# Graph network kernel: the running sum of x in the aggregation moved from VectorE to GpSimd

## The chip, the cores and the metric

The kernel runs on one core of one Trainium2 chip. The metric is the device time of one execution in microseconds, the median over several runs. The core has TensorE (PE, matmuls), VectorE (DVE), ScalarE (ACT), GpSimd (POOL) and SyncE (SP, which here only issues transfers), and 16 DMA engines that all queues share.

## The reference

10,000 nodes with 512 features each, and 12,500 edges sorted by destination (1,250 random pairs in both directions and one loop per node). Two layers follow each other; only the first statistic and the aggregation matter here:

```
xn  = batchnorm(x, norm1_g, norm1_b)              # mean and variance over all 10,000 nodes
agg = segment_sum(xn[src], dst) / max(deg, 1)
conv_out = relu(agg @ W_conv + b_conv)
h_attn   = linear attention over the first 32 nodes, per head
y   = batchnorm(conv_out + h_attn + x, norm2_g, norm2_b)
x   = layernorm(x + y)
x   = layernorm(x + edge attention of layer 2 (q, kv projections, softmax per destination, output projection))
```

The kernel sums the raw rows of x over the edges, and puts the batch norm into the convolution's weight and bias afterwards. For that it needs, by the end of the aggregation, the sum and the sum of squares of x over all nodes.

## The kernel before

The program has four stages, divided by a barrier of all engines: the aggregation (tensors with the prefix `gather_`), the node stage (`node_`), the projections (`qkv_`) and the edge attention (`attend_`). The change lies in the aggregation, which runs from the start to about 330 us of the span.

The edges are cut into 99 chunks (`CHUNKS`) of 127 edges plus one carried row, and x into 79 tiles (`TILES`) of 128 rows. Each engine has an instruction stream of its own with a loop over n = 0..100, all in the same order of n, and they meet only in semaphores. In round n:

- SP loads the window of chunk n+3 (`load_window`, line 396: the destinations of the chunk, spread over all partitions; ring of 3, so it waits for the compare of chunk n), stores the comparison matrix and the sums of chunk n-1 (`store_same`, `store_agg`), and loads tile n+4 of x (`load_tile`, line 390; ring of 4, so it waits until tile n has been summed, semaphore `x_summed`, and squared).
- POOL gathers the x rows of the edges of chunk n+4 with an indirect DMA (`gather`, line 486; ring of 6, so it waits until chunk n-2 has been multiplied).
- DVE makes for chunk n+1 the 0/1 matrix of equal destinations (`compare`, line 582) and four small 0/1 matrices for counting (`digits`, line 588), then adds tile n of x to `x_sum` (`add`, line 597) and the squares of tile n-1 to `x_sq_sum` (`add_square`, line 605).
- ACT copies the sums of chunk n from PSUM (`evacuate`, line 803) and squares tile n (`square`, line 808).
- PE multiplies the 0/1 matrix of chunk n with the gathered rows (`total`, line 853) and counts degrees (`count`, line 859).

Between the rounds, at numbers written out by hand in the dictionaries called `between`, the engines do other work: splitting four weights (DVE line 615), the linear attention over 32 nodes, and in rounds 80 to 86 the totals of `x_sum` and `x_sq_sum` (`column_totals`, line 944, which waits for all 79 tiles), the batch norm and the folded weight. No tile of x is left after round 79, so rounds 80 to 98 have neither of the two adds.

Of the kernel before, what the change touches and what calls it, by code (L numbers as in the profile page):

```python
# [40 lines left out]
ALU = mybir.AluOpType  # L41
# [71 lines left out]
def staged(total, step, parts):  # L113

    for part, lag in parts:
        near = step.ahead(lag)
        if step.reaches(-lag) and near.within(total):
            part(near)
# [8 lines left out]
def landed(step, semaphores):  # L127

    n = len(semaphores)
    return 16 * (step.j * (step.ring // n) + step.slot // n + 1)  # L130


def at(buffers, step):

    return buffers[step.slot % len(buffers)]


def wait_landed(engine, semaphores, step):
    engine.wait_ge(at(semaphores, step), landed(step, semaphores))
# [14 lines left out]
def wait_before(engine, semaphore, step, distance):  # L154

    if step.reaches(distance):
        engine.wait_ge(semaphore, step.n - distance + 1)


def gnn_program(nc, x, src, dst, g1, b1, g2, b2, w_conv, b_conv, fq, fk, fv, fo, projT,  # L160
# [3 lines left out]
    TILES = -(-N // P)  # L164
# [6 lines left out]
    def rows(step):  # L171
        return LAST_ROWS if isinstance(step.n, int) and step.n == TILES - 1 else P
# [27 lines left out]
    with top:  # L200
# [7 lines left out]
        def sem(name):  # L208
            stage_sems.append(nc.alloc_semaphore(f"{name}_{nc.next_id()}"))
            return stage_sems[-1]  # L210

        def sems(name, n):
            return [sem(f"{name}{i}") for i in range(n)]
# [51 lines left out]
        with ExitStack() as ctx:  # L265
# [4 lines left out]
            def chunk(n):  # L270
                return Step(RING, n // RING, n % RING)

            def tile(n):
                return Step(X_RING, n // X_RING, n % X_RING)
# [45 lines left out]
            xs = [sb(f"xs{i}", [P, D]) for i in range(X_RING)]  # L320
            xsq = [sb(f"xsq{i}", [P, D]) for i in range(2)]
            x_sum, x_sq_sum = sb("x_sum", [P, D]), sb("x_sq_sum", [P, D])
            x_loaded, consts = sems("x_loaded", X_RING), sem("consts")
            x_summed, squared, sq_summed, sum_cleared = sem("x_summed"), sem("squared"), sem("sq_summed"), sem("sum_cleared")
# [62 lines left out]
            with nc.Block() as block:  # L387
# [81 lines left out]
                @block.gpsimd  # L469
                def _(pool):  # L470
                    limit = pool.to_reg(N - 1)
                    pool.memset(ones[:, :], 1.0).then_inc(pad_ready, 1)
                    pool.memset(pads[:, :], -2.0).then_inc(pad_ready, 1)
                    pool.wait_ge(pad_ready, 2)
                    pool.memset(pads[0:1, 0:1], -1.0).then_inc(pad_ready, 1)
                    pool.memset(identity[:, :], 0.0).then_inc(ident_ready, 1)
                    pool.wait_ge(ident_ready, 1)
                    pool.affine_select(out=identity[:, :], in_=identity[:, :], compare_op=ALU.not_equal, fill=1.0,
                                       base=0, pattern=[[-1, P]], channel_multiplier=1).then_inc(ident_ready, 1)
                    pool.iota(places_int[:, :], pattern=[[1, P]], base=0, channel_multiplier=0).then_inc(counters, 1)  # L480
                    pool.iota(place_int[:, :], pattern=[[0, 2]], base=0, channel_multiplier=1).then_inc(counters, 1)
                    pool.iota(chunks_int[:, :], pattern=[[1, CHUNKS]], base=0, channel_multiplier=0).then_inc(counters, 1)
                    pool.memset(v_one[:, :, DH:DH + 1], 1.0).then_inc(f_one, 1)
                    pool.memset(minus_half[:, :], -0.5).then_inc(f_one, 1)

                    def gather(s):
                        wait_before(pool, summed, s, RING)
                        pool.indirect_dma_start(out=xg[s.slot][:, :], out_offset=None, in_=x,  # L488
                                                in_offset=bass.IndirectOffsetOnAxis(ap=edge_index[:, s.n, 0:1], axis=0),
                                                bounds_check=limit, oob_is_err=False).then_inc(gathered[s.slot], 16)  # L490

                    def largest_of_all():
                        pool.wait_ge(f_peak["k"], 1)
                        pool.partition_all_reduce(peak_all[:, :], peak["k"][:, :], R, RMAX).then_inc(f_all, 1)

                    def inverse_root():
                        pool.wait_ge(affine, 4)
                        pool.wait_ge(f_one, 2)
                        pool.tensor_tensor(rstd[:, :], var[:, :], minus_half[:, :], ALU.pow).then_inc(root, 1)

                    pool.wait_ge(rows_cleared, RING)
                    pool.wait_ge(table_step, 10)
                    for n in range(AHEAD):
                        gather(chunk(n))
                    between = {43: largest_of_all, 82: inverse_root}
                    for n in range(CHUNKS + LAG):
                        if n in between:
                            between[n]()
                        staged(CHUNKS, chunk(n), ((gather, AHEAD),))

                    places_limit = pool.to_reg(CHUNKS * P - 1)
                    pool.wait_ge(stores_done, 1)
                    pool.wait_ge(mend_cleared, 1)
                    pool.wait_ge(mend_step, 3)
                    pool.indirect_dma_start(out=mend, out_offset=None, in_=agg_dram,
                                            in_offset=bass.IndirectOffsetOnAxis(ap=mend_index[:, 0:1], axis=0),
                                            bounds_check=places_limit, oob_is_err=False).then_inc(mend_got, 16)
                    pool.wait_ge(part_loaded, 16)
                    pool.wait_ge(mended, 1)
                    pool.indirect_dma_start(out=agg_dram, out_offset=bass.IndirectOffsetOnAxis(ap=mend_index[:, 0:1], axis=0),  # L520
                                            in_=mend, in_offset=None,
                                            bounds_check=places_limit, oob_is_err=False).then_inc(mend_stored, 16)
                    pool.wait_ge(mend_stored, 16)

                @block.vector
                def _(dve):
# [61 lines left out]
                    def digits(s):  # L588
# [4 lines left out]
                        dve.tensor_scalar(at(in_tile, s)[:, 0, :], places[:, 0:TILES], own, None, ALU.is_equal)  # L593
                        dve.tensor_scalar(at(in_tile, s)[:, 1, :], places[:, 0:TILES], own, last_place[:, s.n:s.n + 1], ALU.is_equal, ALU.mult)
                        dve.tensor_scalar(at(in_tile, s)[:, 2, :], places[:, 0:TILES], own, last_chunk[:, s.n:s.n + 1], ALU.is_equal, ALU.mult).then_inc(digits_ready, 1)

                    def add(n):
                        s = tile(n)
                        r = rows(s)
                        wait_landed(dve, x_loaded, s)  # L600
                        if n >= 1:
                            dve.wait_ge(x_summed, n)
                        dve.tensor_tensor(x_sum[0:r, :], x_sum[0:r, :], xs[s.slot][0:r, :], ALU.add).then_inc(x_summed, 1)

                    def add_square(n):
                        r = rows(tile(n))
                        dve.wait_ge(squared, n + 1)
                        if n >= 1:
                            dve.wait_ge(sq_summed, n)
                        dve.tensor_tensor(x_sq_sum[0:r, :], x_sq_sum[0:r, :], xsq[n % 2][0:r, :], ALU.add).then_inc(sq_summed, 1)  # L610
# [158 lines left out]
                    for n in range(CHUNKS + LAG):  # L769
                        if n in between:  # L770
                            between[n]()
                        staged(CHUNKS, chunk(n), ((compare, 1), (digits, 1)))
                        if n < TILES:
                            add(n)
                        if 1 <= n <= TILES:
                            add_square(n - 1)

# [197 lines left out]
        with ExitStack() as ctx:  # L975
# [11 lines left out]
            agg_got, x_loaded, y_stored = sems("agg_got", RING), sems("x_loaded", RING), sems("y_stored", RING)  # L987
            ag_cleared, sum_cleared, favored = sem("ag_cleared"), sem("sum_cleared"), sem("favored")
# [145 lines left out]
        with ExitStack() as ctx:  # L1134
# [30 lines left out]
            y_loaded, x_loaded, consts = sems("y_loaded", 4), sems("x_loaded", 4), sem("consts")  # L1165
# [561 lines left out]
```

## Time and profile before

| | before |
|---|---|
| median of 3 runs | 1896.63 us (1891.0 to 1899.2) |
| the profiled execution | 1891.55 us, its span 1889.8 us |
| busy over the span | PE 1670.3, PEld 1199.7, DVE 1562.9, ACT 852.7, POOL 917.2 us |
| DMA packets | 218135, 433.47 MB, 229 GB/s over the span |
| granted TensorE clock | 0.933 of full speed on the mean |

The span goes from the first to the last instruction. Shares are means over four stages with different limits, so a change in the aggregation is read from the aggregation's part of the trace. In the trace a line number is that of the kernel, buffer numbers are left out of names (`gather_xg` is any of the six), and the idle time before an instruction is put down to what ended it. Of instructions of one engine in a row, the spans of neighbours overlap a little, so their distance from start to start is what each costs.

### The profile page before, as it was taken

The numbers are of one execution on the slowest core, as the hardware profiler recorded it, in microseconds if no ns is written. First come the engines' busy times: TensorE is split into PE (matmuls) and PEld (weight loads), VectorE is DVE, ScalarE is ACT, GpSimd is POOL, SyncE is SP. The second block draws the span as 40 slices with busy tenths as digits, with TensorE's granted clock in tenths as the row PEclk, the third lists the DMA queues.
The fourth block names the chain that finished last, engine by engine and source line by source line (L and its number), as shares of the span: only waits on it lengthen the run. The fifth ranks groups of instructions, "written<-read, shape, count | busy, mean of one in ns | idle before, by whom it ended". The sixth has DMA issues, their size and how long they took to land. (4 is left out here: it accounts for less than half of the span.)

```text
span 1889.8 us, 28645 instructions
## 1 busy us (share of the span) xinstructions
PE 1670.3 (88%) x7231; PEld 1199.7 (63%) x7231; DVE 1562.9 (83%) x3587; ACT 852.7 (45%) x2068; POOL 917.2 (49%) x916
## 2 busy tenths in 40 slices
PE   2577776699999599999999999999589999999995
PEld 1132321488888388888888888888356666666663
DVE  6688885599999788888888888888489999999993
ACT  2334432355555222222222222222158888888885
POOL 3345443333332234444344344343358888888873
PEclk9876677799999799999999999999879999999998
DMA  7999986566665355555555555554468887888871
GB/s 237 322 312 309 339 295 218 174 232 228 233 230 188 134 206 204 205 214 205 205 211 205 207 209 205 209 207 174 178 231 274 271 269 267 270 268 270 270 243 46
DMA packets 218135, 433.47 MB, mean 229 GB/s; under 512 B 27784, under 2 KB 67215, under 8 KB 218068
## 3 DMA queue, kind: packets, MB, share of 16 engines
q1 hardware_dynamic: 167204, 262.83, 39.9%
q0 software_dynamic: 50864, 169.93, 26.7%
q8 instruction: 20, 0.33, 0.1%
q14 instruction: 47, 0.39, 0.1%
HBM read 257.91 MB, written 181.68 MB: 233 GB/s over the span
## 5 line engine op out<-in xcount | busy, mean ns | idle before, releaser
L1297 ACT ACTIVATE qkv_x<-qkv_z,qkv_nmr,qkv_rstd 128x512 f32<-128x512 f32 (+1 forms) x79 | 64.5, 816 | 427.7 <-DVE qkv_nmr L1358 427.7
L857 PE MATMUL bank<-gather_xg,gather_same 128*128 128x512 f32 x198 | 152.2, 865 | 94.7 <-DVE gather_same L586 89.9
L488 POOL DMA_INDIRECT gather_xg<-in_x,kept_edge_index x99 | 129.8, 1311 | 155.0 <-PE bank L857 129.6
L1238 POOL TENSOR_TENSOR qkv_rstd<-qkv_veps,qkv_minus_half 128x1 f32<-128x1 f32 (+1 forms) x79 | 43.4, 549 | 317.9 <-DVE qkv_veps L1353 317.9
L1017 POOL DMA_INDIRECT node_ag<-agg_dram,convolve_node_index x79 | 102.0, 1291 | 165.1 <-ACT node_mean_row L1031 148.0
L806 ACT ACTIVATE gather_agg<-bank 128x512 f32<-128x512 f32 x99 | 59.0, 596 | 185.1 <-DMA agg_dram<-gather_agg 93.7
L857 PEld LDWEIGHTS bank<-gather_xg,gather_same 128*128 128x128 f32 x198 | 40.0, 252 | 151.8 <-DVE gather_same L586 118.2
L1486 POOL DMA_INDIRECT attend_kve<-kv_dram,kept_edge_index x99 | 98.7, 997 | 41.2 <-issue 28.4
L1500 POOL DMA_INDIRECT out_dram<-attend_res,kept_edge_index x99 | 104.8, 1059 | 26.4 <-issue 18.4
L257 PE MATMUL bank<-kept_w_o_hi,attend_hi 128*128 128x512 f32 x396 | 116.3, 416 | 0.0
L1482 POOL DMA_INDIRECT attend_qx<-qx_dram,kept_edge_index x99 | 100.2, 1012 | 31.4 <-issue 31.1
L1621 PE MATMUL bank<-attend_pv_e,attend_same 128*128 128x512 f32 x198 | 112.2, 649 | 0.0
L257 PE MATMUL bank<-kept_w_o_hi,attend_lo 128*128 128x512 f32 x396 | 107.2, 392 | 0.0
L257 PE MATMUL bank<-kept_w_o_lo,attend_hi 128*128 128x512 f32 x396 | 107.1, 392 | 0.0
L1233 POOL TENSOR_TENSOR qkv_xc<-qkv_xc,qkv_norm_add 128x512 f32<-128x512 f32 (+1 forms) x79 | 101.7, 1288 | 9.1 <-DVE qkv_norm_add L1336 9.1
L1494 POOL TENSOR_TENSOR attend_rstd<-attend_veps,attend_minus_half 128x1 f32<-128x1 f32 x99 | 88.6, 895 | 35.6 <-ACT attend_veps L1683 28.8
L1253 POOL TENSOR_TENSOR qkv_xb<-qkv_x,qkv_bias_o 128x512 f32<-128x512 f32 (+1 forms) x79 | 102.3, 1294 | 0.0
L1358 DVE SCALAR_TENSOR_TENSOR qkv_nmr<-qkv_mv,qkv_rstd 128x1 f32<-128x1 f32 (+1 forms) x79 | 97.0, 1228 | 2.6 <-POOL qkv_rstd L1238 0.7
L1258 POOL TENSOR_TENSOR qkv_lone_rstd<-qkv_lone_veps,qkv_minus_half 128x1 f32<-128x1 f32 (+1 forms) x79 | 43.4, 549 | 109.5 <-DVE qkv_lone_veps L1393 109.5
L257 PE MATMUL bank<-early_w_q_hi,qkv_hi 128*128 128x512 f32 (+1 forms) x316 | 93.9, 419 | 0.0
L1377 DVE TENSOR_TENSOR qkv_kvo<-bank,qkv_bias_kv 128x512 f32<-128x512 f32 (+1 forms) x79 | 54.6, 691 | 46.6 <-PE bank L257 46.6
L1314 ACT ACTIVATE qkv_lone<-qkv_xb,qkv_lone_nmr,qkv_lone_rstd 128x512 f32<-128x512 f32 (+1 forms) x79 | 64.6, 817 | 55.2 <-DVE qkv_lone_nmr L1399 53.8
(282 smaller groups left out, 4856.3 us busy)
## 6 DMA issues: line engine op xcount, KB each, us to landing
kv_dram<-qkv_kvo SPq DMA_DIRECT2D x78, 512.0 KB
agg_dram<-gather_agg SPq DMA_DIRECT2D x99, 256.0 KB, 5.0
gather_xs<-in_x SPq DMA_DIRECT2D x78, 256.0 KB, 4.7
node_xt<-in_x SPq DMA_DIRECT2D x78, 256.0 KB
y_dram<-node_y SPq DMA_DIRECT2D x78, 256.0 KB, 2.0
qkv_yb<-y_dram SPq DMA_DIRECT2D x78, 256.0 KB, 3.6
qkv_xc<-in_x SPq DMA_DIRECT2D x78, 256.0 KB, 3.4
qx_dram<-qkv_xb SPq DMA_DIRECT2D x78, 256.0 KB, 2.0
```

Source lines behind the costliest of these rows:

```text
L257: m = pe.matmul(psum[0:r, :], a[:, k * P:k * P + r], w[:, k, :], start=first and i == 0 and k == 0, stop=i == 2 and k == KC - 1)
L488: pool.indirect_dma_start(out=xg[s.slot][:, :], out_offset=None, in_=x, in_offset=bass.IndirectOffsetOnAxis(ap=edge_index[:, s.n, 0:1], ax ...
L857: pe.matmul(at(sums, s)[:, :], same[s.slot][:, :], xg[s.slot][:, :], start=True, stop=True).then_inc(summed, 1)
L1017: pool.indirect_dma_start(out=ag[s.slot][:, :], out_offset=None, in_=agg_dram, in_offset=bass.IndirectOffsetOnAxis(ap=node_index[:, s.n:s. ...
L1233: pool.tensor_tensor(at(xc, s)[0:r, :], at(xc, s)[0:r, :], norm2_add[0:r, :], ALU.add).then_inc(x_shifted, 1)
L1253: pool.tensor_tensor(at(xb, s)[0:r, :], at(x1, s)[0:r, :], bias_o[0:r, :], ALU.add).then_inc(xb_ready, 1)
L1358: dve.scalar_tensor_tensor(at(nmr, s)[0:r, :], at(mv, s)[0:r, 0:1], -1.0, at(rstd, s)[0:r, :], ALU.mult, ALU.mult).then_inc(nmr_ready, 1)
L1482: pool.indirect_dma_start(out=qx[s.slot][:, :], out_offset=None, in_=qx_dram[0:N, :], in_offset=bass.IndirectOffsetOnAxis(ap=edge_index[:, ...
L1486: pool.indirect_dma_start(out=at(kve, s)[:, :], out_offset=None, in_=kv_dram[0:N, :], in_offset=bass.IndirectOffsetOnAxis(ap=edge_index[:, ...
L1494: pool.tensor_tensor(rstd[:, c:c + 1], veps[:, c:c + 1], minus_half[:, :], ALU.pow).then_inc(rstd_ready, 1)
L1500: pool.indirect_dma_start(out=out, out_offset=bass.IndirectOffsetOnAxis(ap=edge_index[:, s.n, 3:4], axis=0), in_=at(res, s)[:, :], in_offs ...
L1621: pe.matmul(at(sums, s)[:, :], at(same, s)[:, :], at(pv_e, s)[:, :], start=True, stop=True).then_inc(summed, 1)
```

## The change

The function `add` leaves VectorE's stream and enters GpSimd's, unchanged but for the engine. GpSimd calls it in each round n below 79, right behind the gather of chunk n+4. VectorE keeps `add_square`. GpSimd waits once for `x_sum` to be cleared.

```diff
                     def add(n):            # now in GpSimd's stream
+                        s = tile(n)
+                        r = rows(s)
+                        wait_landed(pool, x_loaded, s)
+                        if n >= 1:
+                            pool.wait_ge(x_summed, n)
+                        pool.tensor_tensor(x_sum[0:r, :], x_sum[0:r, :], xs[s.slot][0:r, :], ALU.add).then_inc(x_summed, 1)
+
+                    pool.wait_ge(sum_cleared, 1)
                     pool.wait_ge(rows_cleared, RING)
                     pool.wait_ge(table_step, 10)
...
                         staged(CHUNKS, chunk(n), ((gather, AHEAD),))
+                        if n < TILES:
+                            add(n)
...
-                    def add(n):            # was in VectorE's stream
-                        s = tile(n)
-                        r = rows(s)
-                        wait_landed(dve, x_loaded, s)
-                        if n >= 1:
-                            dve.wait_ge(x_summed, n)
-                        dve.tensor_tensor(x_sum[0:r, :], x_sum[0:r, :], xs[s.slot][0:r, :], ALU.add).then_inc(x_summed, 1)
-
...
                         staged(CHUNKS, chunk(n), ((compare, 1), (digits, 1)))
-                        if n < TILES:
-                            add(n)
                         if 1 <= n <= TILES:
                             add_square(n - 1)
```

## Rows read from the trace of the kernel before

**Rows 1.** Page, part 2: DMA share of 40 equal slices of the span.

```profile
DMA  7999986566665355555555555554468887888871
```

**Rows 2.** Stretches: start:end, length, busy of each engine, PEclk, DMA share, GB/s.

```profile
100.00:272.00 172.00, 127.33 (x353) 50.91 (x353) 150.27 (x455) 71.64 (x136) 80.29 (x61) 0.72 0.96 324
30.00:272.00 242.00, 171.57 (x455) 66.78 (x454) 203.20 (x594) 99.88 (x178) 107.51 (x80) 0.74 0.93 317
900.00:1200.00 300.00, 300.00 (x1359) 242.72 (x1358) 246.89 (x476) 75.92 (x102) 122.78 (x136) 1.00 0.57 207
```

**Rows 3.** Waits, 30 to 272 us: total us, times, longest.

```profile
POOL gather_xg L488 <- PE bank L857: 124.5, 57, 11.5
...
DVE gather_same L586 <- DMA gather_window<-window_dram: 29.8, 26, 3.6
...
DVE kept_w_o_lo L615 <- ACT kept_w_o_hi L818: 7.5, 1, 7.5
```

**Rows 4.** VectorE's groups, 30 to 272 us: busy us, mean ns.

```profile
L603 DVE TENSOR_TENSOR gather_x_sum<-gather_x_sum,gather_xs 128x512 f32<-128x512 f32 x78 | 53.0, 680 | 0.0
L610 DVE TENSOR_TENSOR gather_x_sq_sum<-gather_x_sq_sum,gather_xsq 128x512 f32<-128x512 f32 x77 | 52.5, 682 | 0.1
L595 DVE TENSOR_SCALAR gather_in_tile<-gather_places,gather_tile_f,gather_last_chunk 128x79 bf16<-128x79 f32 x79 | 26.4, 334 | 0.0
...
L659 DVE TENSOR_SCALAR gather_stage<-gather_stage 32x1024 f32<-32x1024 f32 x4 | 2.6, 675 | 0.0
```

**Rows 5.** Timeline of one round, VectorE and SP: start us, us.

```profile
170.76 0.27 DVE L586 TENSOR_SCALAR gather_same<-gather_window,gather_cols 128x128 f32<-128x128 f32 x1
...
171.79 0.67 DVE L603 TENSOR_TENSOR gather_x_sum<-gather_x_sum,gather_xs 128x512 f32<-128x512 f32 x1
...
172.39 0.67 DVE L610 TENSOR_TENSOR gather_x_sq_sum<-gather_x_sq_sum,gather_xsq 128x512 f32<-128x512 f32 x1
172.49 0.33 SPq L394 DMA_DIRECT2D gather_xs<-in_x  x1
172.86 0.47 SPq L398 DMA_DIRECT2D gather_window<-window_dram  x1
...
172.99 0.27 DVE L586 TENSOR_SCALAR gather_same<-gather_window,gather_cols 128x128 f32<-128x128 f32 x1
```

**Rows 6.** Page, part 5: two GpSimd groups of the whole span.

```profile
L488 POOL DMA_INDIRECT gather_xg<-in_x,kept_edge_index x99 | 129.8, 1311 | 155.0 <-PE bank L857 129.6
...
L1233 POOL TENSOR_TENSOR qkv_xc<-qkv_xc,qkv_norm_add 128x512 f32<-128x512 f32 (+1 forms) x79 | 101.7, 1288 | 9.1 <-DVE qkv_norm_add L1336 9.1
```

**Rows 7.** Line 1358 of the projections: duration ns min/median/max.

```profile
L1358 DVE SCALAR_TENSOR_TENSOR qkv_nmr<-qkv_mv,qkv_rstd x79: 159/1243/1255, 643.2 to 1327.3; 128x1 f32<-128x1 f32 x78, 16x1 f32<-16x1 f32 x1
```

**Rows 8.** Timeline of the projections, where both engines run.

```profile
905.98 1.28 POOL L1233 TENSOR_TENSOR qkv_xc<-qkv_xc,qkv_norm_add 128x512 f32<-128x512 f32 x1
906.77 0.69 DVE L1377 TENSOR_TENSOR qkv_kvo<-bank,qkv_bias_kv 128x512 f32<-128x512 f32 x1 [0.56 <-PE bank L257]
```

**Rows 9.** Timeline of the aggregation: gathers beside VectorE's work.

```profile
184.45 1.00 POOL L488 DMA_INDIRECT gather_xg<-in_x,kept_edge_index  x1 [0.30 <-issue]
...
205.79 1.28 DVE L659 TENSOR_SCALAR gather_stage<-gather_stage 32x1024 f32<-32x1024 f32 x2
...
206.24 1.69 POOL L488 DMA_INDIRECT gather_xg<-in_x,kept_edge_index  x1 [1.34 <-PE bank L857]
...
239.07 0.68 DVE L603 TENSOR_TENSOR gather_x_sum<-gather_x_sum,gather_xs 128x512 f32<-128x512 f32 x1
239.15 2.07 POOL L488 DMA_INDIRECT gather_xg<-in_x,kept_edge_index  x1 [0.30 <-issue]
...
239.67 0.68 DVE L610 TENSOR_TENSOR gather_x_sq_sum<-gather_x_sq_sum,gather_xsq 128x512 f32<-128x512 f32 x1
```

**Rows 10.** Timeline of the attention: GpSimd's small operation after and before an indirect DMA.

```profile
1499.54 0.99 POOL L1486 DMA_INDIRECT attend_kve<-kv_dram,kept_edge_index  x1 [0.30 <-issue]
...
1500.58 0.89 POOL L1494 TENSOR_TENSOR attend_rstd<-attend_veps,attend_minus_half 128x1 f32<-128x1 f32 x1
...
1501.67 1.06 POOL L1500 DMA_INDIRECT out_dram<-attend_res,kept_edge_index  x1 [0.20 <-issue]
```

More of the change, by code:

```diff
@@ L499, in inverse_root, with add @@
                         pool.tensor_tensor(rstd[:, :], var[:, :], minus_half[:, :], ALU.pow).then_inc(root, 1)
+                    def add(n):
+                        s = tile(n)
[5 more added lines that the diff above has]
+                    pool.wait_ge(sum_cleared, 1)
                     pool.wait_ge(rows_cleared, RING)
```

## The prediction

> **What bounds the kernel now.** The change touches one stage of four, and the stages are divided by barriers, so I first looked for what limits that stage. The DMA share by slices [rows 1] stands at 8 to 9 tenths in the aggregation's slices (the first seven) and at 5 to 6 in the two stages after it. The stretches [rows 2] say it finer. The rounds with the two adds run from about 30 to 272 us: 242 us for 79 rounds, or 3.06 us a round. In them the DMA engines are busy 0.93 of the time, and 0.96 from 100 us on. That this is real load, not packets drawn out by waiting, follows from another stretch of the same rows: share over rate is 0.96/324 = 0.0030 here and 0.57/207 = 0.0028 in the projections, where there is room. So the transfers alone would fill 0.93 x 242 = 225 us, and no relief of a compute engine can shorten the stretch by more than some 17 us.
>
> Next the waits of the same stretch [rows 3]. VectorE is idle there for 29.8 us for the window of the next chunk, which a transfer brings, and 7.5 us for one weight; with small ones I take 40 us. It is thus occupied 202 of 242 us. GpSimd spends 124.5 us waiting until TensorE frees a gather buffer: time in which it could add. So two resources are close to full, DMA more than VectorE, and GpSimd is half empty.
>
> One round on the timeline [rows 5] gives VectorE's shortest pace: compare to compare is 172.99 - 170.76 = 2.23 us, of which the compare and the four digit operations take 171.79 - 170.76 = 1.03, the add 0.60 and the square's add 0.60. The mean round is 0.83 us longer than this, which is the waiting and the other work.
>
> **What the change removes.** VectorE loses 79 adds of 0.60 us each (start to start [rows 5]; their spans of 680 ns [rows 4] overlap the next one): 47.4 us. Its occupied time falls from 202 to 155 us. Were VectorE alone the limit, that would be the gain. But DMA takes over after 17 us at most.
>
> SP gains something too. The next load of x is issued at 172.49, 0.03 us after the add of 171.79 has ended, and the window's load follows in the same queue at 172.86 [rows 5]. SP stands behind the add with everything that it issues in a round: the x tile, the next window, the store of the matrix and that of the sums. When the add comes earlier, this queue is released earlier, up to the other semaphore that it waits on, the square of ScalarE. I count this at nothing by itself: it moves transfers ahead on engines that are full already. It does make the wait for windows shorter wherever there is room.
>
> **What the change adds on GpSimd.** A 128x512 fp32 add with both inputs in SBUF takes 1.29 us on this engine (the row of line 1233) [rows 6]. A gather takes 1.31 us on the mean [rows 6], and 1.00 where nothing disturbs it (the one at 184.45) [rows 9]. A small operation starts 0.05 us behind an indirect DMA (1500.58 against 1499.54 + 0.99), and the next indirect DMA 0.20 us behind it [rows 10]. A round on GpSimd is then 1.00 + 0.05 + 1.29 + 0.20 = 2.54 us undisturbed and 2.85 with the gather at its present mean. That is below 3.06, so GpSimd keeps up, with little to spare. Behind the new wait for the x tile stand the later gathers. They are issued five to six rounds before their use, about 15 us, of which their own transfer takes some; a lag of one or two adds costs nothing. The first to suffer from a longer lag would be SP, whose next x load waits for `x_summed`, and with it the windows and VectorE; and at round 80 the column totals.
>
> **What the change adds on VectorE: the port.** This term decides the sign, and the trace of before has it only in pieces.
> First, a VectorE operation of one column, with two inputs in SBUF, that follows GpSimd's 128x512 operation: its median is 1243 ns and its minimum 159 [rows 7]. It stands still until GpSimd is done, 1.08 us longer than its own work. Secondly, a VectorE operation with one input from PSUM that starts within GpSimd's 1.28 us runs its usual 0.69 us [rows 8]: not everything is held up. Thirdly, the other way round: the gather issued at 239.15 beside the two adds of VectorE takes 2.07 us instead of 1.00 and ends 0.87 us behind the second [rows 9]. And the gather issued at 206.24 during two one-input tensor_scalar operations of 1024 columns takes 1.69 us; it also ends 0.86 us behind them. So a tensor_scalar within SBUF holds GpSimd as well. These run at two elements a cycle: 1024 columns take 675 ns, as long as the adds with 512 [rows 4]. Short ones, of 79 and 128 columns, did not lengthen the gather at 184.45, presumably as there are gaps between them.
>
> By this all of VectorE's work in a round, the add of the squares, the compare and the digits (row of line 595 [rows 4]), is of a kind that can be held up by GpSimd's add. The price of one collision is 1.08 us, the saving of one round 0.60. Bounds: no add collides, 0; all 79 do, 79 x 1.08 = 85 us, against 47.4 saved. The break-even is a share of 0.60/1.08 = 0.56. The Trainium skill ("SBUF — State Buffer", section on who interferes with whom) states that GpSimd and VectorE share one pair of ports as an exclusive lock, which VectorE takes with two SBUF inputs or in its two-port mode, and that the second one blocks for the whole instruction. The trace agrees for the two-input and the long one-input operations; by that rule every add on GpSimd that meets VectorE's work costs its remainder.
>
> What share? VectorE would be busy with its own work for 155 of 242 us, 0.64 of the time, and an add on GpSimd that begins in a pause of VectorE still holds up what becomes ready in the 1.3 us after. The add also tends to a bad place: GpSimd's gather is released by the end of a matmul, which started 0.3 us after a compare and takes 1 to 2 us, then takes a microsecond itself, and so the add comes about when the next compare is due. I take 0.8: 79 x 0.8 x 1.08 = 68 us.
>
> **The sum.** VectorE: 202 - 47 + 68 = 223 us occupied, 21 more than now. Its pauses of 40 us shrink, as a slower VectorE finds its windows landed and SP issues them earlier; I keep 25. The stretch becomes 248 us, 6 longer than 242. The rounds from 80 on, which have no add, and the other three stages stay. The profiled execution of before took 1891.55 us (span 1889.8), so the same execution would take some 1897.6; against the median of 1896.6, from which the measured time will more likely be taken, 1902.6. I say 1902.
>
> **The rivals.**
> - *DMA takes it all up, and the port costs little.* If most adds fall into pauses of VectorE (share under 0.5), VectorE is occupied less than now, SP is released earlier, and the stretch goes towards the transfers' 225 us. Speaking for it: GpSimd's 124.5 us of waiting, and the gathers, which no longer meet two adds in a row (their mean of 1311 ns falls towards 1000). Against it: pauses of VectorE exist because transfers are late, and they come in lumps, not one in each round. Half of the 17 us: 8 less, 1888 to 1889. This ends on the faster side of zero, though mostly within what can be measured.
> - *The exclusive port makes one queue of both engines* (the slow side). If nearly every add collides, VectorE's work and GpSimd's adds follow each other: 155 + 85 = 240 us occupied, as much as the whole stretch lasts now. The pauses that transfers and the weight cause then come on top, 20 to 25 us of the 40: 260 to 265 us, 18 to 23 more, 1915 to 1920. Its place is the compare at the head of a round: held up 1.08 us, it delays the matmul, the sums' store and the next window. It decides from a share of about 0.9 on. For it speaks that in the projections 78 of 79 small operations were caught, to the same length. Against it, these follow each other by design, while here the two streams are linked loosely.
> - *No change worth naming*, since transfers set the pace and the freed 47 and the added 68 us both vanish in waiting: within 5 us of 1896.6. This lies next to my forecast, and the measurement can't tell it from it.
> - *GpSimd becomes the pace.* With each gather and each add also waiting for VectorE's add of squares (0.6 us), a round of 2.54 goes to 3.1 to 3.3 us. That gives 245 to 260 us, the same side and range as the second rival.
>
> **How the numbers follow.** A measurement of this kernel can tell about 0.5% (9.5 us) from no change. Chances: my forecast of a slight loss together with the neutral case 0.53; the transfers' gain 0.17, of which 0.12 beyond 0.5%; the port or GpSimd as the pace 0.30, nearly all beyond 0.5%, plus 0.05 for the upper end of the forecast. So faster 0.12, same 0.53, slower 0.35. The range reaches from 1886, near the end that the transfers allow, to 1920, the end of the collisions.
>
> **What would show it.** In the profile of the changed kernel: the group of GpSimd's add at 1.29 us or more; compare, digits or add of squares with means well above the 0.27 us [rows 5], 0.33 and 0.68 us [rows 4] of now, the excess over 79 rounds being the 68 us (0 to 85); gathers with a mean nearer to 1.0; the x loads no longer right behind an add of VectorE; the DMA share from 100 us to the last x tile below 0.96 if I am right, at 0.98 or more in the first rival; the wait of the compare for windows below 29.8 us. GpSimd's wait for buffers should nearly go from 124.5 us to some 30 to 40. If the gathers wait for x tiles instead, or the column totals wait for the sum at round 80, the lag that I counted at nothing is not nothing. I would be wrong if short operations of VectorE slip in between GpSimd's accesses, as the gather did between them, or if the transfers had more room than their share says.

## The result, and the profile after

The changed kernel took 1934.58 us (median of 4 runs, 1931.2 to 1936.33) against 1895.06 us for the kernel before (1891.0 to 1899.2): a ratio of 1.0205, 95% interval 1.0188 to 1.0222, or 39.5 us more. The span of the profiled execution went from 1889.8 to 1934.6 us. It is a loss, as forecast, but far outside its size and the range of 1886 to 1920.

It lies where the change lies. The first compare of the aggregation starts at 28.77 us before and at 29.30 after, the last at 316.44 and 358.61: 41.6 us more of 44.8. The stretches of the changed kernel, with the columns of [rows 2]:

```profile
30.00:317.00 287.00, 196.93 (x454) 75.68 (x454) 257.01 (x517) 101.81 (x177) 206.36 (x156) 0.64 0.83 267
...
100.00:317.00 217.00, 150.67 (x372) 62.75 (x371) 194.84 (x404) 74.07 (x137) 153.68 (x120) 0.62 0.82 261
```

The 79 rounds with sums took 242 us before [rows 2] and 287 now. The DMA share fell from 0.96 to 0.82 in the main part, so the transfers are no longer close to full. VectorE, relieved of 79 adds, is busy for 257 us instead of 203. The page's two GpSimd groups and VectorE's groups from 20 to 390 us (busy us, mean ns) show who has grown:

```profile
L488 POOL DMA_INDIRECT gather_xg<-in_x,kept_edge_index x99 | 124.9, 1261 | 92.1 <-PE bank L858 66.6
...
L507 POOL TENSOR_TENSOR gather_x_sum<-gather_x_sum,gather_xs 128x512 f32<-128x512 f32 (+1 forms) x79 | 105.3, 1333 | 14.2 <-issue 7.3
```

```profile
L604 DVE TENSOR_SCALAR gather_in_tile<-gather_places,gather_tile_f 128x79 bf16<-128x79 f32 x99 | 69.0, 697 | 0.0
L613 DVE TENSOR_TENSOR gather_x_sq_sum<-gather_x_sq_sum,gather_xsq 128x512 f32<-128x512 f32 x78 | 56.5, 724 | 10.7 <-ACT gather_xsq L815 10.7
L597 DVE TENSOR_SCALAR gather_same<-gather_window,gather_cols 128x128 f32<-128x128 f32 x99 | 55.1, 556 | 34.9 <-DMA gather_window<-window_dram 34.6
L606 DVE TENSOR_SCALAR gather_in_tile<-gather_places,gather_tile_f,gather_last_chunk 128x79 bf16<-128x79 f32 x99 | 50.1, 506 | 0.0
L605 DVE TENSOR_SCALAR gather_in_tile<-gather_places,gather_tile_f,gather_last_place 128x79 bf16<-128x79 f32 x99 | 34.9, 353 | 0.0
L602 DVE TENSOR_SCALAR gather_in_place<-gather_places,gather_place_f 128x128 bf16<-128x128 f32 x99 | 30.0, 304 | 0.2 <-PE bank L863 0.2
```

These six operations are the same as before, with the same shapes and counts. In the kernel before, over the same stretch:

```profile
L610 DVE TENSOR_TENSOR gather_x_sq_sum<-gather_x_sq_sum,gather_xsq 128x512 f32<-128x512 f32 x78 | 53.2, 681 | 0.1
...
L594 DVE TENSOR_SCALAR gather_in_tile<-gather_places,gather_tile_f,gather_last_place 128x79 bf16<-128x79 f32 x99 | 32.7, 330 | 0.0
L595 DVE TENSOR_SCALAR gather_in_tile<-gather_places,gather_tile_f,gather_last_chunk 128x79 bf16<-128x79 f32 x99 | 32.6, 329 | 0.0
L591 DVE TENSOR_SCALAR gather_in_place<-gather_places,gather_place_f 128x128 bf16<-128x128 f32 x99 | 28.7, 290 | 0.2 <-PE bank L862 0.2
L586 DVE TENSOR_SCALAR gather_same<-gather_window,gather_cols 128x128 f32<-128x128 f32 x99 | 28.4, 287 | 47.4 <-DMA gather_window<-window_dram 46.7
L593 DVE TENSOR_SCALAR gather_in_tile<-gather_places,gather_tile_f 128x79 bf16<-128x79 f32 x99 | 26.3, 265 | 0.0
```

Their busy time is 295.6 us together after the change, and 201.9 us before it. So VectorE's operations stood still (were "held") for 93.7 us more than before, against the 53.7 us of busy time that the adds took. The difference is 40.0 us. That this is so near to the 39.5 us of the kernel is partly luck, as the pauses of VectorE changed as well. The two profiled executions, which are the ones to compare with the trace, differ by 44.8 us.

What such a hold looks like, on the timeline of both engines in one round that repeats four times in a row at a distance of 3.32 us:

```profile
228.47 1.60 POOL L488 DMA_INDIRECT gather_xg<-in_x,kept_edge_index  x1 [0.41 <-PE bank L858]
228.51 0.68 DVE L613 TENSOR_TENSOR gather_x_sq_sum<-gather_x_sq_sum,gather_xsq 128x512 f32<-128x512 f32 x1
...
229.12 0.27 DVE L597 TENSOR_SCALAR gather_same<-gather_window,gather_cols 128x128 f32<-128x128 f32 x1
229.31 0.27 DVE L602 TENSOR_SCALAR gather_in_place<-gather_places,gather_place_f 128x128 bf16<-128x128 f32 x1
...
229.51 1.94 DVE L604 TENSOR_SCALAR gather_in_tile<-gather_places,gather_tile_f 128x79 bf16<-128x79 f32 x1
...
230.11 1.27 POOL L507 TENSOR_TENSOR gather_x_sum<-gather_x_sum,gather_xs 128x512 f32<-128x512 f32 x1
...
231.37 0.31 DVE L605 TENSOR_SCALAR gather_in_tile<-gather_places,gather_tile_f,gather_last_place 128x79 bf16<-128x79 f32 x1
...
232.43 0.28 DVE L597 TENSOR_SCALAR gather_same<-gather_window,gather_cols 128x128 f32<-128x128 f32 x1
```

The reader is to see three things. GpSimd's gather is itself held by VectorE's add of squares (1.60 us instead of 1.02) and ends 0.88 us behind it. The operation of VectorE that starts at 229.51 should last 0.25 us and lasts 1.94: it stands through the gather's last half microsecond and then through the whole add, until 231.38. And VectorE has no pause in the whole round: 1.62 us of its own and 1.70 us of standing make 3.32.

That the end of a gather holds such an operation by itself can be seen in the kernel before, where GpSimd has no adds:

```profile
147.48 1.00 POOL L488 DMA_INDIRECT gather_xg<-in_x,kept_edge_index  x1 [2.00 <-PE bank L857]
...
147.93 0.56 DVE L595 TENSOR_SCALAR gather_in_tile<-gather_places,gather_tile_f,gather_last_chunk 128x79 bf16<-128x79 f32 x1
```

By its usual 0.31 us the operation would end at 148.24. It ends at 148.49, with the gather, and so loses 0.25 us.

The second place is round 43, with GpSimd's reduction over partitions. Timeline of GpSimd and SP, then VectorE's next compare:

```profile
190.69 0.39 POOL L494 PARTITION_ALL_REDUCE gather_peak_all<-gather_peak_k  x1 [6.07 <-issue]
...
191.28 1.25 POOL L488 DMA_INDIRECT gather_xg<-in_x,kept_edge_index  x1 [0.20 <-issue]
...
199.79 1.25 POOL L507 TENSOR_TENSOR gather_x_sum<-gather_x_sum,gather_xs 128x512 f32<-128x512 f32 x1 [7.25 <-issue]
201.07 0.33 SPq L394 DMA_DIRECT2D gather_xs<-in_x  x1
...
201.45 0.43 SPq L398 DMA_DIRECT2D gather_window<-window_dram  x1
```

```profile
DVE gather_same L597 <- DMA gather_window<-window_dram: 34.6, 15, 11.4
...
POOL gather_x_sum L507 <- issue: 7.3, 1, 7.3
```

The gather follows the reduction at once, but the first tensor operation after it waits 7.3 us for nothing that the profile shows. SP's x load comes 0.03 us after the add, and the window that VectorE needs stands behind that load. VectorE's next compare (205.20 us) comes after 9.07 us of idle time, the hole of round 43. The waits (20 to 390 us; total, times, longest) give the same from the other side.

### The profile page after: what moved, and what is told of

It is laid out like the page before. It is cut to its first block and busy times, and to the rows that moved or that the text cites. A ratio compares the mean times of both kernels' runs of the same rounds, so it can differ in the third digit from the quotient of the medians.

```text
span 1934.6 us, 28645 instructions
## 1 busy us (share of the span) xinstructions
PE 1697.6 (88%) x7231; PEld 1210.1 (63%) x7231; DVE 1616.0 (84%) x3508; ACT 855.4 (44%) x2068; POOL 1016.9 (53%) x995
## 5 line engine op out<-in xcount | busy, mean ns | idle before, releaser
L858 PE MATMUL bank<-gather_xg,gather_same 128*128 128x512 f32 x198 | 163.8, 928 | 92.1 <-DVE gather_same L597 92.1
L488 POOL DMA_INDIRECT gather_xg<-in_x,kept_edge_index x99 | 124.9, 1261 | 92.1 <-PE bank L858 66.6
L1487 POOL DMA_INDIRECT attend_kve<-kv_dram,kept_edge_index x99 | 98.6, 996 | 41.6 <-issue 28.5
L507 POOL TENSOR_TENSOR gather_x_sum<-gather_x_sum,gather_xs 128x512 f32<-128x512 f32 (+1 forms) x79 | 105.3, 1333 | 14.2 <-issue 7.3
```

Source lines behind the costliest of these rows:

```text
L507: pool.tensor_tensor(x_sum[0:r, :], x_sum[0:r, :], xs[s.slot][0:r, :], ALU.add).then_inc(x_summed, 1)
L858: pe.matmul(at(sums, s)[:, :], same[s.slot][:, :], xg[s.slot][:, :], start=True, stop=True).then_inc(summed, 1)
L1487: pool.indirect_dma_start(out=at(kve, s)[:, :], out_offset=None, in_=kv_dram[0:N, :], in_offset=bass.IndirectOffsetOnAxis(ap=edge_index[:, ...
```

## The experiments

The theory after the result: GpSimd's add holds nearly everything that VectorE does here, whatever the data (port theory). Its main rival: the add moved into a longer chain of waits, since SP's x load, and in its queue the windows, wait for an add that stands behind gathers. Each experiment was timed beside the kernel before; times below are medians. The ratio, with its 95% interval, is not exactly that of the two medians.

**1. An add on GpSimd that nobody needs.** The kernel before, plus:

```diff
+                    def spare_add(n):
+                        pool.wait_ge(spare_done, n + 1)
+                        pool.tensor_tensor(spare_sum[:, :], spare_sum[:, :], spare_sum[:, :], ALU.add).then_inc(spare_done, 1)
...
                         staged(CHUNKS, chunk(n), ((gather, AHEAD),))
+                        if n < TILES:
+                            spare_add(n)
```

> The kernel before, with every add kept on VectorE, and besides it one 128x512 add of GpSimd behind each gather of rounds 0 to 78, on a scratch tile of its own that nobody waits for. Port theory: GpSimd's operation holds the port against VectorE however little it has to do with the data, so the loss of the change appears without any of its semaphores: VectorE's work in the stretch grows by some 79 x 1.2 = 95 us and the kernel goes from 1895 to 1935 to 1965 us. Rival (the wait chain: SP's load of x, and with it the windows, stands behind GpSimd's add): nothing here hangs on the added operation, so 1890 to 1900.

Measured: 1944.97 us against 1893.36, ratio 1.0271 (1.0254 to 1.0288). VectorE's and GpSimd's groups:

```profile
L604 DVE TENSOR_SCALAR gather_in_tile<-gather_places,gather_tile_f,gather_last_chunk 128x79 bf16<-128x79 f32 x99 | 58.2, 588 | 0.0
L595 DVE TENSOR_SCALAR gather_same<-gather_window,gather_cols 128x128 f32<-128x128 f32 x99 | 57.5, 581 | 24.0 <-DMA gather_window<-window_dram 23.9
```

```profile
L505 POOL TENSOR_TENSOR gather_spare_sum<-gather_spare_sum 128x512 f32<-128x512 f32 x79 | 96.8, 1225 | 10.0 <-issue 7.7
```

The two lines of VectorE had means of 329 and 287 ns before. All six together are held 77.2 us. No semaphore ties this add to VectorE or SP, so the wait chain is out as the main cause, and the port theory stands. The estimate of 95 us was too high, but the time fell into the expected range. The kernel is 51.6 us slower and the holds are 77.2; most of the difference is in VectorE's wait for windows, which shrank from 46.7 to 23.9 us.

**2. The same change with 8 columns, and 3. with half of them.** In both, GpSimd's add is cut; in the third, VectorE adds the other half.

```diff
-                        pool.tensor_tensor(x_sum[0:r, :], x_sum[0:r, :], xs[s.slot][0:r, :], ALU.add)
+                        pool.tensor_tensor(x_sum[0:r, 0:8], x_sum[0:r, 0:8], xs[s.slot][0:r, 0:8], ALU.add)      # 2
+                        pool.tensor_tensor(x_sum[0:r, 0:D // 2], ..., xs[s.slot][0:r, 0:D // 2], ALU.add)         # 3
+                        dve.tensor_tensor(x_sum[0:r, D // 2:D], ..., xs[s.slot][0:r, D // 2:D], ALU.add)          # 3
```

> The changed kernel, its semaphores and its order untouched, but GpSimd adds only the first 8 of 512 columns (the sum of x is left out for the others). Port theory: a short hold, so VectorE keeps nearly the whole 47 us that it was relieved of, the transfers become the limit, and the time is 1880 to 1895. Wait-chain rival: SP still waits for GpSimd, whose add still stands behind the gather, so most of the loss stays, 1915 to 1935.

> The changed kernel with the sum shared: GpSimd adds columns 0 to 255, VectorE columns 256 to 511 (0.33 us a round). Port theory: the held time goes with the length of GpSimd's operation, about 0.65 us less a round, while VectorE has 0.33 us more of its own: 1905 to 1922, between before and after. Wait-chain rival: the same order and one more semaphore, 1932 or more.

Measured: with 8 columns 1897.16 us, ratio 1.0019 (1.0007 to 1.0032); with half 1908.34 us, ratio 1.0080 (1.0063 to 1.0097). All semaphores and queues of the change are in place in both, and the loss goes with the length of GpSimd's operation: 0.2, 0.8 and 2.05%. The holds are 1.5, 33.6 and 93.7 us. Experiment 3 fell into its expected range, but experiment 2 ended above its own: VectorE, with 52 us less to do than before, brought nothing. Its wait for windows took the place, 97.5 us instead of the 46.7 of the kernel before, and GpSimd waits the 66.9 us for buffers that it waited with the full add too:

```profile
DVE gather_same L597 <- DMA gather_window<-window_dram: 97.5, 64, 11.6
POOL gather_xg L488 <- PE bank L858: 66.9, 44, 7.8
```

**4. GpSimd adds first and gathers second.**

```diff
-                        staged(CHUNKS, chunk(n), ((gather, AHEAD),))
                         if n < TILES:
                             add(n)
+                        staged(CHUNKS, chunk(n), ((gather, AHEAD),))
```

> The changed kernel with the order of GpSimd's two operations in a round exchanged: add of tile n, then gather of chunk n+4. In the changed kernel the end of the gather and the add hold VectorE in one piece, up to 1.7 us. Port theory: the total of what is held stays, but falls elsewhere: 1915 to 1935, not back to 1895. If the place alone were at fault (the add at the next compare), it would fall to 1900 or below.

Measured: 1914.64 us, ratio 1.0111 (1.0091 to 1.0132), just below the expected range. The six groups are held 81.5 us instead of 93.7, and half of the loss is gone. Of the operations held by 0.7 us or more, 29 met a gather's end and an add in one piece, against 57 in the changed kernel, and 35 met an add alone, against 12. So the order of the two does count, and the time fell by more (18 us) than the total of the holds (12 us). Why is not shown; where a hold falls may be the other part. That it would be the place alone is refuted: the kernel stays 1.1% slower than before.

**5, 6 and 7. Without the reduction of round 43**, in the changed kernel, in the kernel before, and in that of experiment 2:

```diff
-                        pool.partition_all_reduce(peak_all[:, :], peak["k"][:, :], R, RMAX).then_inc(f_all, 1)
+                        pool.tensor_tensor(peak_all[:, :], peak["k"][:, :], ones[0:R, 0:HEADS], ALU.mult).then_inc(f_all, 1)
```

> The changed kernel with GpSimd's reduction over partitions in round 43 replaced by a product with ones on 32x8 elements (the maximum over rows is left out). After that reduction GpSimd's next tensor operation starts 7.3 us late, and the x load, the windows and VectorE stand behind it (9.1 us of idle VectorE). If this hole is a part of the loss by itself: 8 to 12 us faster than the changed kernel, 1922 to 1927. If the port alone explains all 40 us and the hole is filled again later: within 3 us of 1934.

> The kernel before with the same replacement, as the control of the last run. There GpSimd's first tensor operation after the reduction is the inverse root in round 82, which starts some 5 us late; VectorE waits 3.8 us for it. So 3 to 5 us faster than before, 1888 to 1891; unchanged if the wait is covered.

> The changed kernel with an add of only 8 of 512 columns on GpSimd (the sum of the others left out) and without the reduction: VectorE relieved of 47 us, next to no hold, no hole. Its distance to the control without the reduction is what the relief is worth. By the prediction's floor of the transfers: up to 17 us less than the control, 1873 to 1885. If a chain of waits through rings sets the pace and neither VectorE nor the transfers' rate: within 5 us of the control.

Measured, against a kernel before at 1896.02 us: the changed kernel 1920.72 us, ratio 1.0131 (1.0111 to 1.0151); the kernel before 1889.14 us, 0.9961 (0.9936 to 0.9986); the one with 8 columns 1887.92 us, 0.9965 (0.9947 to 0.9984). Experiment 5 came out just below its expected range and experiment 6 within it. Without the reduction the change costs 1.0131/0.9961 = 1.0171, and with it 1.0205. The hole is thus worth some 0.3%, 6 to 7 us of the 39.5, beyond what the reduction costs the kernel before as well. This is an estimate and not clear of noise: the intervals of the three ratios together come to about 0.36% either way. The relief of VectorE is worth nothing that can be measured: experiments 6 and 7 differ by 1.2 us, within both intervals. Their stretches from 100 to 270 us, first of 6, then of 7:

```profile
100.00:270.00 170.00, 121.81 (x328) 48.63 (x327) 143.24 (x435) 70.24 (x132) 77.53 (x59) 0.72 0.94 316
```

```profile
100.00:270.00 170.00, 121.08 (x343) 50.58 (x344) 111.96 (x378) 70.19 (x132) 78.97 (x117) 0.74 0.94 320
```

VectorE is busy for 31 us less, and the DMA share is the same 0.94. So VectorE's work was not the limit of the kernel before. What was is left open: experiment 7 came out as was expected for a chain of waits through the rings (within 5 us of the control), and not as expected for the transfers' floor (up to 17 us less). A share of 0.94 leaves room for about 10 of these 170 us, and nothing was tried that tells the rate of the transfers from the waits for their landing.

**8. Three short operations in a form that left GpSimd alone.** In the changed kernel the compare and two of the digits also write out the sum of their row.

```diff
-  dve.tensor_scalar(same[s.slot][:, :], at(window, s)[:, :], dcol[:, s.n:s.n + 1], None, ALU.is_equal)
+  dve.tensor_scalar(same[s.slot][:, :], at(window, s)[:, :], dcol[:, s.n:s.n + 1], None, ALU.is_equal, ALU.add, accum_out=row_count[:, s.n, 0:1])
```

> The changed kernel, in which three of VectorE's five short operations of a round (the compare, the place matrix, the first tile matrix) also write out the sum of their row to a tile that nobody reads. The Trainium skill (SBUF — State Buffer, who interferes with whom) leaves this form of tensor_scalar out of those that take the two-port mode. If the hold belongs to the mode: these three keep their usual length beside GpSimd's add, and only the other two and the add of squares are stretched (to 1.3 us and more). If GpSimd's add holds every operation of VectorE: the three are stretched as before, the compare to a mean of 0.56 and the first tile matrix to 0.70 us. Either way they cost about 0.1 us more each, 24 us in all; time 1915 to 1950.

Measured: 1911.95 us, ratio 1.0094 (1.0077 to 1.0111): faster than the changed kernel by 1.1%, although VectorE has more to do, and just below the expected range. One round on the timeline:

```profile
227.11 0.34 DVE L603 TENSOR_SCALAR_CACHE_REDUCE gather_in_place<-gather_places,gather_place_f 128x128 bf16<-128x128 f32 x1
227.24 1.28 POOL L508 TENSOR_TENSOR gather_x_sum<-gather_x_sum,gather_xs 128x512 f32<-128x512 f32 x1
...
227.38 0.29 DVE L605 TENSOR_SCALAR_CACHE_REDUCE gather_in_tile<-gather_places,gather_tile_f 128x79 bf16<-128x79 f32 x1
...
227.59 1.00 DVE L606 TENSOR_SCALAR gather_in_tile<-gather_places,gather_tile_f,gather_last_place 128x79 bf16<-128x79 f32 x1
...
228.51 0.31 DVE L607 TENSOR_SCALAR gather_in_tile<-gather_places,gather_tile_f,gather_last_chunk 128x79 bf16<-128x79 f32 x1
```

The operation at 227.38 runs its full speed in the middle of GpSimd's add; the next, in the old form on the same columns, stands until GpSimd is done at 228.52. The groups agree: the three in the new form have means of 337, 337 and 288 ns, and line 606, in the old form, has 679 ns (330 before). So the hold of the short operations belongs to the plain form of tensor_scalar, not to VectorE as a whole. The add of squares, with its two inputs in SBUF, is held too where it meets GpSimd's add. It did so three times in the changed kernel, here beside an add from 255.85 to 257.12:

```profile
255.78 1.90 DVE L613 TENSOR_TENSOR gather_x_sq_sum<-gather_x_sq_sum,gather_xsq 128x512 f32<-128x512 f32 x1 [4.68 <-ACT gather_xsq L815]
```

The sentence of the Trainium skill ("SBUF — State Buffer", who interferes with whom) that the form with an accumulator is not among those that take the two-port mode agrees with this trace: 288 ns against 697 for the same first tile matrix.

**9. GpSimd's late operation paid elsewhere, in the kernel before.** A 128x4 product right behind the reduction:

```diff
                         pool.partition_all_reduce(peak_all[:, :], peak["k"][:, :], R, RMAX).then_inc(f_all, 1)
+                        pool.wait_ge(f_one, 2)
+                        pool.tensor_tensor(warm[:, :], minus_half[:, :], minus_half[:, :], ALU.mult)
```

> The kernel before, all adds on VectorE, with one 128x4 product of GpSimd right behind its reduction over partitions in round 43; nothing reads its output. The delay of GpSimd's first tensor operation after the reduction (7 to 8 us) is then paid in round 43, where only the gathers stand behind it, issued five rounds ahead, and no longer in round 82, where VectorE waited 3.8 us for the inverse root. If the ring of gathers covers it: 2 to 4 us faster than before, 1891 to 1893. If it does not: 1895 to 1903.

Measured: 1897.28 us against 1897.48, ratio 0.9993 (0.9977 to 1.0009). No change. The delay did move, as GpSimd's timeline shows:

```profile
176.05 2.31 POOL L494 PARTITION_ALL_REDUCE gather_peak_all<-gather_peak_k  x1 [8.41 <-issue]
186.97 0.19 POOL L496 TENSOR_TENSOR gather_warm<-gather_minus_half 128x4 f32<-128x4 f32 x1 [8.62 <-issue]
```

The inverse root of round 82 then waits 2.6 us instead of 8.6. What it saves there doesn't show in the time. After 186.97 ten gathers follow without a wait for a buffer, which speaks for a ring that had run dry. This is the second branch of the expectation (1895 to 1903, if the ring does not cover the delay); the hoped-for 2 to 4 us did not come.

**10. Both mitigations together**: the order of experiment 4 and the three forms of experiment 8.

> The changed kernel with both mitigations of the hold: GpSimd adds before it gathers, and three of VectorE's short operations are in the form that ran beside GpSimd unhindered. If the hold is the whole loss apart from the hole of round 43 and the transfers are the floor: 1900 to 1910, near the run with 8 columns (1897) and never below before. If relieving VectorE still were worth something once the hold is small: below 1893.

Measured: 1899.35 us against 1897.48, ratio 1.0003 (0.9990 to 1.0015), just below the 1900 to 1910 that were expected. The whole loss is gone, and no gain stands in its place. No version with this change beat the kernel before; the runs without the reduction that did (0.4%) leave a part of the computation out.

VectorE's account and the time side by side. "Held" is the busy time of the six groups above 201.9 us; "net" takes in the adds of x on VectorE against its 53.7 us of before, and in 8 and 10 the 23 to 24 us of reading accumulators:

| kernel | held us | net of VectorE us | time, us over before |
|---|---|---|---|
| 2, 8 columns | 1.5 | -52 | +3.8 |
| 10, first and new form | 39 | +9 | +1.9 |
| 3, half | 33.6 | +15 | +15.0 |
| 8, new form | 48 | +18 | +15.9 |
| 4, add first | 81.5 | +28 | +21.3 |
| changed kernel | 93.7 | +40 | +39.5 |
| 1, unlinked add | 77.2 | +77 | +51.6 |

Below zero the time doesn't follow. Above it does in the rough: nearly one to one in experiments 3 and 8 and in the changed kernel, clearly less in 10, 4 and 1. In 8 and 10 "held" includes what the new form costs by itself.

## Why the prediction was wrong

**What bounds the kernel: right that it is not VectorE, the rest not shown.** The forecast took the transfers as the floor and gave at most 17 us for any relief. Experiments 6 and 7 give 1 us, at a DMA share of 0.94. This fits full transfers, and it fits a chain of waits for them as well.

**The relief of 47 us: right in size, worthless.** VectorE lost 53.7 us of spans, and the time kept none of it.

**The share of collisions: about right.** I took 0.8, or 63 adds. Over the timeline of the changed kernel 69 operations of the six groups run 0.7 us or more beyond their usual length (23 compares, 26 of line 604, 12 of line 606 and 8 others), which is 0.87 of 79.

**The price of a collision: the step that failed.** The prediction took 1.08 us from [rows 7], and from that a bound of 79 x 1.08 = 85 us, which it called the end of the collisions. The timeline gives 101 us for the 69, or 1.47 us on the mean and up to 1.77. (The groups differ by only 93.7 us because the kernel before has short holds of its own, by the ends of its gathers.) The 12 that met an add alone lost 0.99 us each, close to the 1.08. The other 57 began before the end of the gather and lost 1.57. The row was the wrong one to bound with: in the projections GpSimd's add follows another small operation, while here it comes 0.04 us behind a gather whose last part holds VectorE's plain tensor_scalar operations as well. Both holds form one piece. The missing half of it stood in [rows 9], where the gather was seen to need the port, but only as a cost for GpSimd; I never asked what the gather's end does to VectorE, and so added nothing for it. With 101 instead of 68 us the prediction's own sum would have been 202 - 47 + 101 + 25 = 281 us, 39 over 242. The trace has 287, and the rest is mostly pauses. Of the 33 us that the term lacked, some 27 lie in the price and 6 in the share.

**The pauses: nearly right.** The forecast kept 25 us of VectorE's pauses. In the 287 us it is idle for 287 - 257 = 30 us, of which 9 are the hole.

**"A lag costs nothing": wrong in one place.** The wait was named, with SP and the windows behind it, and counted at nothing because gathers have a lead of five rounds. But the x load has a lead of 4 only, and the add of round 43 came 7.3 us late behind the reduction. By experiments 5 and 6 this costs 6 to 7 us, an estimate at the edge of the noise. A row for it was there: in the kernel before, the inverse root of round 82 waits 8.60 us on "issue", on an engine whose last operation besides gathers had been the reduction.

```profile
283.69 1.05 POOL L499 TENSOR_TENSOR gather_rstd<-gather_var,gather_minus_half 128x4 f32<-128x4 f32 x1 [8.60 <-issue]
```

**The rivals.** The second, one queue of both engines, came closest in mechanism: at 3.32 us a round without a pause of VectorE it is what the timeline shows. Its price was the same too small one. I gave all slow cases 0.35. The first rival, a gain of 8 us, and the third, no change worth naming, are refuted. GpSimd as the pace is not what happened: it still waits 66.6 us for buffers, where I expected 30 to 40. The gathers' mean went from 1311 to 1261 ns only, as they now meet the add of squares and VectorE's longer work.

**What stays open.** What sets the pace of the kernel before (experiment 7), how much of the loss the hole of round 43 is, and why experiment 4 gained more than its holds. TensorE's granted clock was 0.72 in the main part before and 0.62 after, and its chunk matmuls take 928 ns on the mean instead of 865; whether this added something or only followed from the slower pace was not tried.

## What to carry to other kernels

Before an elementwise operation is moved from VectorE to GpSimd, list VectorE's plain tensor_scalar operations in the same stretch: those that it meets stand until GpSimd is done, so what counts is not GpSimd's free time but the length of its operation, together with the end of an indirect DMA issued right before it. Ask also whether the relieved engine is the limit: here 52 us less on VectorE with next to no hold gave nothing, with the DMA engines busy 0.94 of the time. And where an engine with a semaphore that others wait on has a custom operation in its stream, read the time of the next tensor operation behind it.

## What the runs showed of the hardware that was not expected

- An indirect DMA issued by GpSimd holds VectorE's plain tensor_scalar operations near its end (0.56 us instead of 0.31 in the kernel before), and the hold joins with that of the add behind it: a 79-column tensor_scalar of 0.25 us took 1.94.
- The same tensor_scalar writing its accumulator ran in 0.29 us in the middle of GpSimd's add. It costs about 0.02 to 0.05 us more plus 0.08 us for the read of the accumulator, and the changed kernel gained some 22 us from it (experiment 8).
- After GpSimd's reduction over partitions, its next tensor operation started 7.3 to 8.6 us late, while an indirect DMA in between started after 0.20 us.
